# The place of the u copies and of the state matmuls in the drain of a recurrent layer with a gated feed-forward part

**Trace summary.** One profiled execution on the slowest core, in us unless ns is written; L12 is line 12 of the kernel. 1 busy time (PEld: TensorE's weight loads), 2 busy tenths in 40 slices (PEclk: granted clock), 3 DMA queues, 4 the chain that ended last, 5 costly groups with the idle time before them and its releaser, 6 DMA issues.

```text
span 535.4 us, 10401 instructions; the slowest of 8 cores (529.0 to 535.4 us)
## 1 busy us (share of the span) xinstructions
PE 496.7 (93%) x2624; PEld 223.2 (42%) x2624; DVE 375.9 (70%) x755; ACT 365.3 (68%) x748; POOL 172.4 (32%) x167
## 2 busy tenths in 40 slices
PE   0598899999899999999999999999999999799996
PEld 0344344444344444444444444444444444334442
DVE  3848567666659787868787877879696547555544
ACT  2342644667678788787887878787876787969521
POOL 7110002133303333333333333424243233635322
PEclk9999899999899999999999999999999999989999
DMA  7999929833946767666757473747365542553332
GB/s 230 164 256 205 183 71 245 170 99 88 176 132 139 184 172 193 163 178 148 197 125 218 128 193 135 190 149 199 101 148 130 138 119 82 156 196 119 136 140 80
DMA packets 47745, 83.99 MB, mean 157 GB/s; under 512 B 29252, under 2 KB 29380, under 8 KB 46920
## 3 DMA queue, kind: packets, MB, share of 16 engines
q1 hardware_dynamic: 44520, 68.64, 47.3%
q0 software_dynamic: 3168, 14.68, 13.8%
HBM read 70.33 MB, written 16.91 MB: 163 GB/s over the span
## 4 chain that ended last, share of the span: by engine, by line
PE 75%; DVE 8%; issue 7%; ACT 6%; DMA 3%; DVEq 1%; ACTq 0%; SPq 0%
PE bank L380 27%; PE bank L512 19%; PE bank L495 19%; PE bank L544 3%; ACT pzb L746 2%; PE bank L517 2%; DMA xnt_h<-xn_h 2%; PE bank L532 2%; DVE st L823 1%; DVE st L824 1%; DMA xb<-x 1%; PE bank L554 1%; PE bank L452 1%; ACT al_sb L679 1%; DVE wstf L952 1%
## 5 line engine op out<-in xcount | busy, mean ns | idle before, releaser
L315 POOL TENSOR_TENSOR area<-area 128x1024 f32<-128x1024 f32 x31 | 73.1, 2358 | 253.3 <-DVE area L912 253.3
L512 PE MATMUL bank<-wb_h,xnt_h 128*128 128x512 bf16 x512 | 120.9, 379 | 0.0
L495 PE MATMUL bank<-wvo_h,xnt_h 128*128 128x512 bf16 x512 | 117.3, 382 | 0.4 <-ACT al_sb L679 0.4
L746 ACT ACTIVATE pzb<-pzb,bkc 128x128 f32<-128x128 f32 x256 | 109.9, 517 | 0.0
L495 PEld LDWEIGHTS bank<-wvo_h,xnt_h 128*128 128x128 bf16 x512 | 49.8, 99 | 57.2 <-issue 4.6
L512 PEld LDWEIGHTS bank<-wb_h,xnt_h 128*128 128x128 bf16 x512 | 48.4, 97 | 55.3
L340 POOL TENSOR_SCALAR_AFFINE_SELECT pzb<-pzb 128x1024 f32<-128x1024 f32 x32 | 63.6, 1988 | 20.0 <-DMA pzb<-pzs 20.0
L1038 DVE TENSOR_TENSOR area<-bank,bbc 128x512 f32<-128x512 f32 x64 | 43.7, 686 | 33.3 <-PE bank L517 32.9
L380 PE MATMUL bank<-wq_h,xnt_h 128*128 128x512 bf16 x256 | 62.5, 391 | 2.1 <-DMA xnt_h<-xn_h 2.0
L380 PE MATMUL bank<-wk_h,xnt_h 128*128 128x512 bf16 x256 | 60.6, 381 | 1.5 <-DVE q_sb L847 0.9
L380 PE MATMUL bank<-wal_h,xnt_h 128*128 128x512 bf16 x256 | 61.9, 385 | 0.0
(11 more groups left out here) (123 smaller groups left out, 621.0 us busy)
## 6 DMA issues: line engine op xcount, KB each, us to landing
pzb<-pzs SPq DMA_DIRECT2D x32, 512.0 KB, 5.0
area<-x SPq DMA_DIRECT2D x32, 512.0 KB, 3.4
out<-area SPq DMA_DIRECT2D x31, 512.0 KB, 6.0
xb<-x SPq DMA_DIRECT2D x22, 512.0 KB, 5.6
xb<-x POOLq DMA_DIRECT2D x4, 512.0 KB, 24.8
wv_h<-wv POOLq DMA_DIRECT2D x2, 1024.0 KB, 24.4
wo_h<-wo POOLq DMA_DIRECT2D x2, 1024.0 KB, 30.8
wb_h<-wb POOLq DMA_DIRECT2D x2, 1024.0 KB, 15.0
```

Of the source, the lines that this page charges most:

```text
L315: e.tensor_tensor(xr(j), xr(j), tb(j), op=ALU.add).then_inc(s_o, 1)
L495: ins = e.matmul(bank[4 + hf][:], xnt(j, kk), wvo_h[:, co:co + 512], start=(kk == 0), stop=(kk == KCH - 1))
L512: e.matmul(bank[6 + hf][:], xnt(j, kk), wb_h[:, co:co + 512], start=(kk == 0), stop=False)
L746: e.activation(out=t[:, :, h:h + 1], in_=t[:, :, h:h + 1], func=AF.Exp, bias=bkc[:, b + h:b + h + 1]).then_inc(s_wex, 1)
```

**Old kernel.**

| what | value |
|---|---|
| time, median of 3 | 536.57 us (533.66 to 536.92) |
| profiled execution | 536.95 us, span of its slowest core 535.4 us |
| TensorE (PE) busy | 496.7 us, 93% |
| VectorE (DVE) busy | 375.9 us, 70% |
| ScalarE (ACT) busy | 365.3 us, 68% |
| GpSimd (POOL) busy | 172.4 us, 32% |
| spans of the 8 cores | 529.0 to 535.4 us |
| L1038 on DVE (base's sum with its bias), idle before it | 33.3 us, of which 32.9 for PE L517 |

**Computes.**

```python
xn = layernorm(x)
q, k = xn @ W_q.T, xn @ W_k.T                  # 8 heads of 64
v = xn @ W_v.T
b = (q * k).sum(-1) / 8
a = -softplus(xn @ W_alpha_w.T + W_alpha_b).sum(-1)
# per head h and step t, held in logarithms in the reference:
#   z_t = exp(a_t) z_(t-1) + exp(b_t)
#   n_t = exp(a_t) n_(t-1) + exp(b_t) v_t
#   y_t = sum over h of n_t / z_t
s = y @ W_o.T
gating = softmax(xn @ router_w.T + router_b)   # 8 experts
mid = xn @ lora_A                              # rank 8
lora = einsum(mid, lora_B, gating)
g = silu(xn @ base_w.T + base_b + 2 * lora)
out = x + s * g
```

**Modification.** On ScalarE, u_out(j) stands ahead of gate_exp. On VectorE, gate_softmax of the drain moves from directly behind gate_max to behind u_out(j) and ahead of the gates, decays and base_out. On TensorE, state moves ahead of mix for every odd tile but the last, in the drain and before it, and waits itself for both copies of u.

```diff
@@ state, TensorE
             def state(p):
 
+                e.wait_ge(s_ulo, 2 * p + 2)
+                e.wait_ge(s_uhi, 2 * p + 2)
                 e.wait_ge(s_eer, 2 * p + 2)
@@ main loop, TensorE
                 if j >= 0:
-                    mix(j)
                     if j % 2 == 1 and j // 2 < NP - 1:
                         state(j // 2)
+                    mix(j)
@@ main loop, ScalarE
                     if i < NS:
                         softplus(i)
+                    if j >= 0:
+                        u_out(j)
                     if i >= NS and i % 2 == 0 and (i - 4) // 2 < NP:
                         gate_exp((i - 4) // 2)
-                    if j >= 0:
-                        u_out(j)
@@ main loop, VectorE
                     if i >= NS and i % 2 == 0 and (i - 4) // 2 < NP:
                         gate_max((i - 4) // 2)
-                        gate_softmax((i - 4) // 2)
...
                         u_out(j)
                     if L <= i < NS:
                         logits(i)
+                    if i >= NS and i % 2 == 0 and (i - 4) // 2 < NP:
+                        gate_softmax((i - 4) // 2)
```

**Effect.** New time over old: 0.9843, so faster.

The changed kernel takes 527.17 us (median of 4, 525.76 to 529.70) beside 535.83 us for the kernel before (median of 4). The ratio is 0.9843, 95% interval 0.9812 to 0.9874: faster by 1.6%, or 8.7 us between the medians. In some executions the cores of one die or of both have a lower granted clock and the time is longer; ratios and mean spans leave these out, and of the one profiled execution of that kind (ScalarE's and VectorE's part alone, granted clock 0.86 to 0.91) only stages that ran at a granted clock of 1.00 are read.

A forecast was written before the change was run, and what follows sets the result against it. The prediction took TensorE to bound the kernel, busy 496.7 of 535.4 us. Gains of 1.0 + 3.1 + 1.0 = 5.1 us less 0.5 gave 4.6 us, 536.6 to 532.0 us, range 529.8 to 534.8.

The forecast's parts named there:

- The two waits: Tiles 22 and 24: TensorE's second half of the mix stops waiting for VectorE's copy of u; 1.0 + 3.1 us gained.
- The clock: Behind tile 24: the next u chain no longer runs at a lower granted clock, 3.56 us not 4.57; 1.0 us gained.
- The state's matmuls ahead of the odd tile's carry: Steady stages: the new order removes nothing, as the copies of u are there already; counted as zero.
- 0.5 us was to come back at tile 25: Tile 25: silu, gate and next copy of u come only about 1.2 us earlier, TensorE some 5; 0.5 us new waiting.
- The wait of 0.9 us for gr_h: TensorE's wait for gr_h, 0.9 us, stays as it was before the change.
- the state's new wait for both copies of u: All fifteen pairs: late copies cost 0.4 us a pair, 6 us, giving 538 us; slower by over 1% had chance 0.06.

**Why the forecast had the direction and missed the size.**

The main cause of the measured gain is the stage of tile 24, the second of the two drain stages with gate work (tile 22's is the first). There VectorE's softmax of the gates stood ahead of its copy of u, TensorE's mix waited 3.1 us for that copy, and the idle time brought TensorE's clock down afterwards. With VectorE's softmax moved behind the copy and nothing else changed, the kernel took 527.7 us beside 534.4, ratio 0.9864, against 0.9843 for the whole change, and with the move on VectorE and ScalarE at tile 24 alone 528.7 us beside 534.85, ratio 0.9881. The forecast named this mechanism and the place. It summed it to 4.6 us and 532.0 us; 8.7 us were measured. Two terms failed: what the lowered clock costs was taken from one core, and the place of the state's matmuls was put at nothing. Term by term:

- The two waits were taken as their idle times, 1.0 + 3.1 = 4.1 us. They measured 1.3 + 3.4 = 4.7 us. Beside each idle time stands about 0.3 us more. The core of before whose clock held (core 0) shows how at tile 24:

```profile
461.94 0.39 PE L544 MATMUL bank<-area,wst_h 128*128 128x512 bf16 x1
465.43 0.38 PE L544 MATMUL bank<-area,wst_h 128*128 128x512 bf16 x1 [3.10 <-DVE area L962]
465.77 3.61 PE L495 MATMUL bank<-wvo_h,xnt_h 128*128 128x512 bf16 x16
```

From the first mix matmul to the u chain pass 3.83 us, and 0.44 where the two run back to back: 3.39 us. The idle time is counted from the first one's modelled end, 0.39 us behind its start, where a matmul back to back would have started at 0.22; that is 0.17 us, and 0.12 stand ahead of the u chain. Of the wait itself 1.7 us were not the softmax's own work: GpSimd's mask held VectorE's two products up, and with the mask alone held back the wait was 1.4 us. The forecast took the 2.27 us as they stood, which did it no harm.
- The clock was sized from one core, whose next u chain took 4.57 us and not 3.56: 1.0 us. Over the eight cores the stage from tile 24 to 25 took 11.6 us where the clock held and 13.3 at the median, 14.4 at most, so the term was 1.7 us for a median core and up to 2.8. With the idle time filled by 14 useless matmuls, and the wait left in, the stage took 11.5 to 11.6 us on all cores, and the kernel 533.1 us beside 534.4 (ratio 0.9969, 0.9951 to 0.9987). That is this term by itself. The step that failed is the size read from a single core. The Trainium skill (TensorE: Matmul & The Clock Gate, part 1 on the HAM clock gate, "What's actually happening") says that the clock is not scaled in frequency but gated, throttled by default and released by activity; by that rule the filler had to keep it, and the runs agree.
- The state's matmuls ahead of the odd tile's carry were said to remove nothing. This is the step that failed outright. With that part alone the kernel took 533.4 us beside 534.85, ratio 0.9974 (0.9954 to 0.9994): 1.4 us. The ten pairs from tile 1 to 21 are 0.1 us shorter each: after the mix TensorE takes 0.54 us to come to a matmul with 32-column weights and 0.44 to one with 128. The forecast looked only for waits, and this is no wait but the step between two sorts of matmul, of which the new order has one fewer. What in the engine makes the step is open.
- Of the gain 0.5 us was to come back at tile 25, where VectorE's next copy would be late behind the moved softmax. The place was right, and about 0.2 us came (0.18 us ahead of state's first matmul, which starts 0.26 us after that copy ends). But the softmax alone does not cost it: with VectorE's part alone, where state stays behind the mix, nothing came back, tile 24 to 25 took 8.2 us and 25 to 31 the 50.6 us of before. So the two parts get in each other's way a little: state, moved forward, needs the copy sooner. The profile puts the 0.18 us down to issue; that it is this wait is argued from the times.
- The wait of 0.9 us for gr_h stayed, as said. That the state's new wait for both copies of u would cost in the steady stages, the way in which the time could have gone up, did not come about: tiles 1 to 21 took 280.3 us in place of 281.2, so the copies were there.

Corrected, the sum is by the stages of the median core 1.3 + 3.4 + 1.7 + 1.6 - 0.6 = 7.4 us. The 1.6 is the state part alone from tile 1 to 31 (1.0 from 1 to 21, 0.1 at 22, 0.3 at 23, 0.3 from 25 to 31), and the 0.6 is what that part does not add once VectorE's is there: 0.3 at tile 23, 0.2 behind tile 25 and 0.1 at tile 24. The mean span over all cores fell by 7.5 us (530.7 to 523.2). The other 1.3 us of the 8.7 are not in any stage that the change touches. In its first comparison the kernel before came out at 535.83 us and in two later ones at 534.85 and 534.44, and its slowest profiled core had lost 3.3 us between tiles 0 and 1. They are counted as the spread of the slowest of eight cores, which is argued and not shown.

ScalarE's part, its copy of u ahead of the gates' exponential, shows no gain: the ratio was 0.9864 with VectorE's part alone and 0.9861 with both, each within 0.003 or so.

**What to carry to other kernels.**

When an in-order engine has a small job that nobody needs soon and a copy that TensorE needs now, put the copy first; here one moved call on VectorE was worth 1.4%. Count a wait of TensorE as its idle time, plus some tenths for the restart, plus the clock it loses behind it, and take the last from all cores and not from one: it was 0 to 2.8 us for the same 3.1 us wait. Where small matmuls of another shape stand between large ones, count the changes of shape in both orders and look at the starts of neighbouring groups, since a tenth of a microsecond in a loop of fifteen shows in the time.

**What the runs showed of the hardware.**

- The gates' products, two VectorE tensor_tensors on 128x128 bf16, took 0.49 us together in a steady stage and 2.27 us when GpSimd's affine_select (1.99 us on 128x1024 f32) started at the same moment; the first of them then lasted 2.07 us, until 0.07 us behind the mask's end. With the mask held back until they were done they took 0.49 us again, and the kernel 529.8 us beside 534.85 (ratio 0.9904). Of the 2.27 us that the profile counts as busy, 1.8 were thus waiting. The Trainium skill (SBUF — State Buffer, "Who interferes with whom") says that a VectorE instruction with two SBUF inputs contends with a GpSimd one that reads SBUF, and that the order of issue decides which of them blocks. The traces agree on the first, 1.8 us longer beside a mask of 1.99 us. They do not settle the second: on all eight cores the product's recorded start lies 0.01 to 0.02 us ahead of the mask's, and it is the product that is held up. VectorE's sum of weights, which has one input, took 1.21 us while the same mask ran beside it, and 1.21 us without.
- TensorE's clock came down behind 3.1 us of idle time on seven of eight cores and held on one; it held on all eight behind 1.4 us, and on all eight where 14 matmuls filled the 3.1 us.
- Between two 512-column matmuls whose weights differ in shape (8x128, 128x128, 128x32) TensorE took 0.31 to 0.33 us from start to start where it takes 0.22 between two of 128x128; with one such change fewer, a stretch of ten pairs was 1.0 us shorter.
- Useless work made the kernel faster: 14 matmuls more, 1.4 us less by the mean span of all cores and 1.7 by the ratio of the times.
